# A three-expert mixture kernel: warm-up, unsplit early rows, one-batch products, gate products and DRAM layouts changed together

**Profiler page.** How to read it: one execution, slowest core, us unless ns; L and a number is a source line. 1 busy time by engine, 2 the same in 40 slices (tenths; PEclk the granted TensorE clock), 3 DMA queues, 4 the chain that set the end, 5 groups by cost and what they waited for, 6 DMA issues and landing times.

```text
span 104.0 us, 1744 instructions; the slowest of 8 cores (98.7 to 104.0 us)
## 1 busy us (share of the span) xinstructions
PE 94.4 (91%) x638; PEld 81.7 (79%) x638; DVE 47.1 (45%) x100; ACT 43.4 (42%) x109; POOL 23.0 (22%) x26
## 2 busy tenths in 40 slices
PE   6506999999999999999999999799999999999870
PEld 1003358888888899899999999696599999999870
DVE  0029699989330200855432451343032410289991
ACT  5022469320911362794242558441059210269300
POOL 5005340379630000282070000000000000037220
PEclk9985589999999999999999999976999999999997
DMA  1769900019999999999999895000000000000023
GB/s 21 109 117 390 358 33 0 0 41 331 290 268 306 296 366 325 322 350 353 322 332 352 316 385 240 3 0 0 0 0 0 6 0 0 0 9 0 0 91 111
DMA packets 4024, 16.74 MB, mean 161 GB/s; under 512 B 688, under 2 KB 1584, under 8 KB 2480
## 3 DMA queue, kind: packets, MB, share of 16 engines
q0 software_dynamic: 1440, 10.49, 30.3%
q1 hardware_dynamic: 2432, 6.10, 18.4%
q10 hardware_dynamic: 144, 0.05, 0.3%
HBM read 16.11 MB, written 0.52 MB: 160 GB/s over the span
## 4 chain that ended last, share of the span: by engine, by line
PE 74%; DVE 10%; DMA 7%; ACT 3%; issue 2%; ACTq 1%; SPq 0%
PE hid L322 22%; PE hid L333 16%; PE out_bank L343 16%; DMA raw<-swi_in 7%; PE job_bank L352 7%; PE job_bank L343 6%; PE job_bank L391 4%; PE job_bank L455 2%; DVE h_lo L627 2%; ACT wo_hi L531 2%; DVE last L799 2%; DVE acc L791 2%; DVE acc L804 1%; ACTq L213 1%; DVE acc L793 1%
## 5 line engine op out<-in xcount | busy, mean ns | idle before, releaser
L627 DVE SCALAR_TENSOR_TENSOR h_lo<-hid,h_hi 128x256 fp32r<-128x256 f32 (+1 forms) x32 | 15.4, 489 | 22.4 <-ACT h_hi L519 22.3
L519 ACT ACTIVATE h_hi<-hid 128x256 fp32r<-128x256 f32 (+1 forms) x32 | 13.9, 437 | 23.6 <-PE hid L322 21.0
L333 PE MATMUL hid<-xs_raw,raw 128*128 128x128 f32 (+1 forms) x128 | 18.1, 275 | 0.8 <-ACT h_plain L519 0.7
L333 PEld LDWEIGHTS hid<-xs_raw,raw 128*128 128x128 f32 x128 | 16.5, 191 | 1.7 <-ACT h_plain L519 1.0
L343 PE MATMUL out_bank<-h_hi,wo_hi 128*128 128x256 f32 (+1 forms) x40 | 13.5, 339 | 0.3 <-DVE h_lo L627 0.3
L343 PE MATMUL out_bank<-h_lo,wo_hi 128*128 128x256 f32 (+1 forms) x40 | 13.0, 326 | 0.0
L343 PE MATMUL out_bank<-h_hi,wo_lo 128*128 128x256 f32 (+1 forms) x40 | 13.0, 326 | 0.0
L519 ACT ACTIVATE h_plain<-hid 128x128 f32<-128x128 f32 (+1 forms) x32 | 7.1, 255 | 11.6 <-PE hid L333 11.6
L267 POOL DMA_INDIRECT raw<-wi_in,row_of x5 | 5.5, 1100 | 23.7 <-PE job_bank L352 18.7
L333 PE MATMUL hid<-x_raw,raw 128*128 128x512 f32 x8 | 6.3, 964 | 4.6 <-DMA raw<-swi_in 4.6
L322 PE MATMUL hid<-x_hi,wiB_hi 128*128 128x256 f32 x32 | 9.9, 308 | 0.0
(11 more groups left out here) (102 smaller groups left out, 177.7 us busy)
## 6 DMA issues: line engine op xcount, KB each, us to landing
raw<-swo_in SPq DMA_DIRECT2D x2, 512.0 KB, 7.9
raw<-swi_in SPq DMA_DIRECT2D x1, 1024.0 KB, 9.3
raw<-swo_in SPq DMA_DIRECT2D x1, 1024.0 KB, 13.6
g_sb<-g_in SPq DMA_DIRECT2D x1, 768.0 KB, 18.7
x_raw<-x_in SPq DMA_DIRECT2D x2, 256.0 KB, 6.9
raw<-swi_in SPq DMA_DIRECT2D x1, 512.0 KB, 8.5
raw<-swi_in SPq DMA_DIRECT2D x2, 128.0 KB, 7.4
raw<-swi_in SPq DMA_DIRECT2D x1, 256.0 KB, 7.7
```

Source lines behind the costliest of these rows:

```text
L333: mm = pe.matmul(hid[s % HIDS][:, 0:n], w[:, o:o + P], x[:, c, x0:x0 + n], start=(c == 0), stop=(c == DC - 1))
L519: act.activation(to[:, s % FC, o:o + n], hid[s % HIDS][:, 0:n], ACT.Relu).then_inc(h_hi_done, 1)
L627: dve.scalar_tensor_tensor(out=h_lo[:, f, 0:n], in0=hid[s % HIDS][:, 0:n], scalar=0.0, in1=h_hi[:, f, 0:n].bitcast(F32), op0=ALU.max, op1= ...
```

**Timings so far.**

| what | value |
|---|---|
| median of 3 runs | 105.56 us (105.25 to 114.59) |
| profiled execution, its own time | 106.05 us |
| span of its slowest core (of 98.7 to 104.0 over the cores) | 104.0 us |
| PE busy | 94.4 us, 91% |
| DVE / ACT / POOL busy | 47.1 / 43.4 / 23.0 us |
| share of the chain of waits: PE / DVE / DMA / ACT | 74% / 10% / 7% / 3% |
| read from HBM | 16.11 MB |

**Reference program.**

```python
# x: (64 batches, 64 tokens, 256), label: (64,), wi (5,256,1024), wo (5,1024,256),
# swi (2,256,1024), swo (2,1024,256), g1 (768,256), g2 (256,3); all float32
s0 = relu(x @ swi[0]) @ swo[0]                 # shared expert 0, "A"
s1 = relu(x @ swi[1]) @ swo[1]                 # shared expert 1, "B"
h  = relu(einsum('bsd,bdf->bsf', x, wi[label]))
eo = einsum('bsf,bfd->bsd', h, wo[label])      # the expert of each batch's label
gate_in = concatenate([eo[:, 0], s0[:, 0], s1[:, 0]], axis=-1)
w  = softmax(relu(gate_in @ g1) @ g2, axis=-1)
out = x + eo * w[:, 0] + s0 * w[:, 1] + s1 * w[:, 2]
```

**Modification.**

- Warm-up: four products of a 128x128 tile of ones instead of two of a single column.
- Expert A: four plain float32 steps instead of two; its first weights come in five pieces (`WIA_ENDS`), and the second half of x is loaded through ACT's queue.
- The row numbers for the gathers are computed before the splitting work on DVE; POOL no longer computes remainders.
- Expert B's weights are loaded directly behind A's; the gather of the last one-batch job goes into the buffers of BIG as soon as BIG's weights have been split.
- The two one-batch jobs swap operands in the first product: x is held in the array and 512 columns of weights stream through it, the two jobs in two column groups, 2 steps in place of 16; ACT copies the result out, PE transposes it, and two relus of 512 columns follow.
- Gate: the six g1 products of 256 columns go into four column groups of 32; DVE copies the parts out and a product with `fold` adds them. The logits come one step later.
- The first half of the output gets its expert-A term on DVE, the second on POOL (before: the other way round); x, shared weights and output lie in DRAM as one contiguous block per transfer.

```diff
-PLAIN = 2
+PLAIN = 4
+WIA_ENDS = (0, 1, 2, 4, 6, 8)
+PLAIN_PIECE = (0, 1, 2, 2)
-WARMUP = 2
-B0 = FC * (1 + JOBS)
+WARMUP = 4
+PAIR0_STEP = FC * (1 + JOBS - len(PAIR))
+PAIRH = 2
+B0 = PAIR0_STEP + 2 * PAIRH
-        raw_job = [raw[4:6], raw[6:8], raw[0:2], raw[4:6], raw[6:8]]
+        raw_job = [raw[4:6], raw[6:8], raw[0:2], raw[4:6], raw[0:2]]
...
+            sp.dma_start(x_raw[:, 0], x_in[0]).then_inc(x_loaded[0], 16)
+            for i in range(len(wiA_loaded)):
                 load_wiA(i)
...
-            sp.wait_ge(gathered[1][1], 16)
+            sp.dma_start(raw_B[0][:, :], block_of(swi_in[1], 0, WCOL)).then_inc(wB_loaded[0], 16)
+            sp.dma_start(raw_B[1][:, :], block_of(swo_in[1], 0, WCOL)).then_inc(wB_loaded[1], 16)
...
-            for c in range(DC):
-                pool.wait_ge(x_hi_done, c + 1)
-                pool.tensor_tensor(x_lo[:, c], x_raw[:, c], x_hi[:, c].bitcast(F32), ALU.subtract).then_inc(x_lo_done, 1)
-            pool.wait_ge(w_hi_done, A_WI + 2)
-            pool.tensor_tensor(wi_lo[:, LATE:], raw_A[0][:, LATE:], wi_hi[:, LATE:].bitcast(F32), ALU.subtract).then_inc(late_lo_done, 1)
...
             pool.wait_ge(h_used, job0(1))
             gather(3)
-            pool.wait_ge(h_used, job0(2))
+            pool.wait_ge(w_lo_done, BIG_WO + 2)
             gather(4)
...
+            def hidden_pair(half):
+                s = PAIR0_STEP + half
+                hid_free(s)
+                to = hid[s % HIDS][:, :].rearrange("p (g q) -> p g q", q=P)
+                for c in range(DC):
+                    for i, n in enumerate(PAIR):
+                        if half == 0 and c == 0:
+                            pe.wait_ge(gathered[n][0], 16)
+                            pe.wait_ge(xs_done, B)
+                        w = raw_job[n][0][:, :].rearrange("p (e g k q) -> p e k g q", e=PAIRH, k=DC, q=P)
+                        x0, _ = tokens(n)
+                        mm = pe.matmul(to[i * S:(i + 1) * S], xs_raw[:, c, x0:x0 + S], w[:, half, c],
+                                       start=(c == 0), stop=(c == DC - 1), skip_group_check=True)
+                mm.then_inc(hid_full, 1)
+            def turn_hidden(half):
+                s = PAIR0_STEP + PAIRH + half
+                hid_free(s)
+                pe.wait_ge(eye_loaded, 16)
+                pe.wait_ge(h_hi_done, PAIR0_STEP + half + 1)
+                for g in range(FC // PAIRH):
+                    o = (half * (FC // PAIRH) + g) * P
+                    t = pe.transpose(hid[s % HIDS][:, g * P:(g + 1) * P], pair_h[:, o:o + P], eye[:, :])
+                t.then_inc(hid_full, 1)
...
-            one = nc.const_aps.tensor(1.0, [P, 1], F32)
+            pe.wait_ge(ones_done, 1)
             for _ in range(WARMUP):
-                pe.matmul(hid[HIDS - 1][0:1, :], one, one.to_broadcast([P, 512]), start=True, stop=True)
+                pe.matmul(hid[HIDS - 1][:, :], ones[:, :], ones[:, 0:1].to_broadcast([P, 512]), start=True, stop=True)
...
+            hidden_pair(0)
+            owed.pop(0)()
+            hidden_pair(1)
+            owed.pop(0)()
+            owed.pop(0)()
+            turn_hidden(0)
+            owed.pop(0)()
+            turn_hidden(1)
...
+            def gate_hidden(j, src):
+                g = j % GROUPS
+                return pe.matmul(job_bank[0][g * GROUP:(g + 1) * GROUP, 0:D], src, g1_sb[:, j, :], start=(j < GROUPS),
+                                 stop=(j + GROUPS >= K3 * DC), tile_position=(0, g * GROUP), skip_group_check=True)
...
+            def gate_fold():
+                pe.wait_ge(parts_kept, 1)
+                for m in range(DC):
+                    mm = pe.matmul(gh[m], gate_part[:, m * P:(m + 1) * P], fold[:, :], start=(m == 0), stop=True,
+                                   skip_group_check=True)
                 mm.then_inc(gate_pe, 1)
...
                 if s == B0 + FC + 2:
+                    gate_fold()
+                if s == B0 + FC + 3:
                     gate_logits()
...
             count_labels()
-            take_labels(0, 2)
+            take_labels(0, JOBS)
+            name_rows()
+            for c in range(DC):
+                dve.wait_ge(x_hi_done, c + 1)
+                dve.tensor_tensor(x_lo[:, c], x_raw[:, c], x_hi[:, c].bitcast(F32), ALU.subtract).then_inc(x_lo_done, 1)
             lower(A_WI)
...
-            add_last(0, (0, 1)).then_inc(half_summed, 1)
+            ordered(add_last(0, (0, 1)))
...
+            dve.tensor_tensor(share, share, by_token(s_out, 0), ALU.add).then_inc(half_done, 1)
+            dve.wait_ge(pool_step, 3)
```

More of the change, by code:

```diff
@@ L50 @@
 SMALLTOK = 2 * S
-PLAIN = 2
+PLAIN = 4
+WIA_ENDS = (0, 1, 2, 4, 6, 8)
+PLAIN_PIECE = (0, 1, 2, 2)
 LAG = 4
+GROUP = 32
+GROUPS = P // GROUP
 HIDS = 4
@@ L65, in job0, with chunk_of @@
     return FC * (1 + n)
+def chunk_of(s):
+    return (s - B0) % FC if s >= B0 else s % FC
 def is_split(s):
@@ L134, in build @@
         h_plain = sb("h_plain", [P, FC, SMALLTOK])
-        pair_out, eye = sb("pair_out", [P, D]), sb("eye", [P, P])
+        pair_h, pair_out, eye = sb("pair_h", [P, F]), sb("pair_out", [P, D]), sb("eye", [P, P])
+        fold, gate_part = sb("fold", [P, B]), sb("gate_part", [P, D])
         e_slots = sb("e_slots", [P, DC, SLOTS * S])
@@ L138, in build @@
         s_out = sb("s_out", [P, DC, TOK])
-        s_first = sb("s_first", [P, DC, B])
+        s_first = sb("s_first", [P, DC, GROUP])
         last = sb("last", [P, HALVES, DC, HTOK])
@@ L170, in build @@
         gathered = [[sem(f"wi{n}_gathered"), sem(f"wo{n}_gathered")] for n in range(JOBS)]
-        wiA_loaded = [sem(f"wiA_loaded{i}") for i in range(PLAIN + 2)]
+        wiA_loaded = [sem(f"wiA_loaded{i}") for i in range(len(WIA_ENDS) - 1)]
         meta_loaded, g_loaded, eye_loaded = sem("meta_loaded"), sem("g_loaded"), sem("eye_loaded")
@@ L196, in build, with block_of @@
             PIECES += [(src, hi, lo, 0, H), (src, hi, lo, H, WCOL)]
-        LATE = WCOL - 2 * DC * P
         A_WI, A_WO, BIG_WI, BIG_WO, B_WI, B_WO = range(0, len(PIECES), 2)
-        PIECE_LOADED = wiA_loaded[PLAIN:] + woA_loaded + [w for w in (*gathered[BIG], *wB_loaded) for _ in range(2)]
+        PIECE_LOADED = wiA_loaded[-2:] + woA_loaded + [w for w in (*gathered[BIG], *wB_loaded) for _ in range(2)]
+        def block_of(w, a, b):
+            return w[P * a:P * b].rearrange("(p n) -> p n", p=P)
         def tokens(n):
@@ L228, in _ @@
         def _(sp):
-            ends = [f * DC * P for f in range(PLAIN + 1)] + [H, WCOL]
             def load_wiA(i):
-                a, b = ends[i:i + 2]
-                sp.dma_start(raw_A[0][:, a:b], swi_in[0, :, a:b]).then_inc(wiA_loaded[i], 16)
-            for c in range(DC):
[L235 to L238, removed]
+                a, b = (f * DC * P for f in WIA_ENDS[i:i + 2])
+                sp.dma_start(raw_A[0][:, a:b], block_of(swi_in[0], a, b)).then_inc(wiA_loaded[i], 16)
+            sp.dma_start(x_raw[:, 0], x_in[0]).then_inc(x_loaded[0], 16)
+            for i in range(len(wiA_loaded)):
                 load_wiA(i)
             for i in range(2):
-                sp.dma_start(raw_A[1][:, i * H:(i + 1) * H], swo_in[0, :, i * H:(i + 1) * H]).then_inc(woA_loaded[i], 16)
-            sp.wait_ge(gathered[1][1], 16)
+                sp.dma_start(raw_A[1][:, i * H:(i + 1) * H], block_of(swo_in[0], i * H, (i + 1) * H)).then_inc(woA_loaded[i], 16)
+            sp.dma_start(raw_B[0][:, :], block_of(swi_in[1], 0, WCOL)).then_inc(wB_loaded[0], 16)
+            sp.dma_start(raw_B[1][:, :], block_of(swo_in[1], 0, WCOL)).then_inc(wB_loaded[1], 16)
+            sp.wait_ge(gathered[BIG][1], 16)
             sp.dma_start(eye[:, :], eye_in).then_inc(eye_loaded, 16)
-            sp.dma_start(raw_B[0][:, :], swi_in[1]).then_inc(wB_loaded[0], 16)
-            sp.dma_start(raw_B[1][:, :], swo_in[1]).then_inc(wB_loaded[1], 16)
+            sp.dma_start(fold[:, :], fold_in).then_inc(g_loaded, 16)
+            sp.wait_ge(gathered[PAIR[1]][1], 16)
             sp.dma_start(g1_sb[:, :, :], g1_in.rearrange("p (j n) -> p j n", n=D)).then_inc(g_loaded, 16)
             sp.dma_start(g2_sb[:, :, :], g2_in.rearrange("p (m k) -> p m k", k=K3)).then_inc(g_loaded, 16)
-            sp.wait_ge(half_done, 1)
-            sp.dma_start(out[:, :, 0:HTOK], acc[:, :, 0:HTOK]).then_inc(stored, 16)
             for m in range(DC):
                 sp.wait_ge(out_done, 1 + m)
-                sp.dma_start(out[:, m, HTOK:TOK], acc[:, m, HTOK:TOK]).then_inc(stored, 16)
+                sp.dma_start(out[1, m], acc[:, m, HTOK:TOK]).then_inc(stored, 16)
             sp.wait_ge(stored, 16 * (1 + DC))
@@ L316, in hidden_split @@
             def hidden_split(s, hi, lo, xhi, xlo, x0, n):
-                f = s % FC
+                f = chunk_of(s)
                 hid_free(s)
@@ L377, in project_B @@
             def project_B(s, chunks=range(DC)):
-                f, half = s % FC, (s - B0) // FC
+                f, half = chunk_of(s), (s - B0) // FC
```

(84 more changed lines are left out.)

60 lines of the change are left out of this document (27 added, 33 removed).

**Predicted.** TensorE, busy 91% of the span, was taken to bound the kernel. Gains of 2 and perhaps 0.5 us at the start, 4.7 in the one-batch jobs and 0.3 at gate and end sum to 7.5: 105.6 - 7.5 = 98.1 us, range 95.2 to 101.5.

**After the run.** New time over old: 1.026, so slower.

The changed kernel takes 108.23 us (median of 10 runs, 107.63 to 109.41). The ratio to the kernel before is 1.026, with an interval of 1.021 to 1.031: slower by 2.6%. The ratio leaves out executions of either kernel in which some cores were disturbed; in the kernel before these stand near 114 us and raise its plain median over 10 runs to 107.98. In a later call the changed kernel took 108.08 us, ratio 1.016 (1.009 to 1.022): slower again, by less.

What follows compares the result with a forecast made beforehand.

Steps and rivals of the forecast that it cites:

- What shortens TensorE's own work before the tail comes off the end: Whole kernel: TensorE is busy 91% of the span, so cutting its work ahead of the tail shortens the run.
- The way to the other side: Half clock through four plain steps (12.6 us, not 9.05) and again in the one-batch stage: 108 us; chance of slower 0.04.
- Start: Expert A's first four steps: 9.05 us become 7.0, 2 us gained, perhaps 0.5 more from smaller, earlier loads.
- One-batch jobs: Stage of the two one-batch jobs: 13.4 us become about 8.7 with operands swapped, 4.7 us gained.
- Gate: g1 products: 1.68 + 0.79 us become two rounds of 0.44 and a short fold, 1.3 us gained on TensorE.
- VectorE's sums set the end: Kernel's end: logits come 1.4 us later and VectorE's sums follow, so gate and end together gain about 0.3 us.
- The sum of 7.5 us: Whole change: the gains of start, one-batch jobs and gate together, taking 105.6 us to 98.1.

**Why the prediction was wrong.**

**Main cause.** The prediction was 98.1 us, measured were 108.2 us. The change did take the work and the waits off TensorE, and then TensorE lost a fifth of its clock: on all eight cores, in each of 16 executions, the granted clock fell from 1.00 to 0.81 at 10 to 13 us and stayed there to the end (means 0.82 to 0.84, where the profiled execution of the kernel before has 0.945 to 1.000). In a variant with a pause of about 1 us added, where some pairs of cores were spared, the spared cores took 96.3 us and the others 107.0: the low clock costs 10.7 us, more than the 7.5 us that the whole change was to bring.

**What brings it down.** This stays open in part. On one chip two variants of the change differ clearly: with the old warm-up and four plain steps 16 of 24 core pairs lost their clock, with the dense warm-up and two plain steps 2 of 16. That points to the two further plain steps, which also close a pause near 10 us. The dense warm-up isn't needed (16 of 24 without it) and isn't enough (3 of 16 in the kernel before). On a second chip every variant was struck: the changed kernel in 16 of 16 pairs, with a pause of about 1 us behind its second plain step in 21 of 28, with two plain steps and fast products in the pause in 24 of 24; the kernel before in 1 of 44. On a third chip none was struck much: two plain steps in 0 of 24, the same with the old warm-up in 5 of 32, the changed kernel with the gathers and expert B's loads put back late in 4 of 32. On the first and the third the changed kernel itself was not run, so how much of this is the chip's was not separated.

The traces narrow it down. The pause is no safe remedy: on three cores the clock fell 0.4 to 0.8 us after TensorE had gone idle in it. And a fuller DMA did not bring the early falls: the DMA engines are as busy up to 11 us with the transfers put back late (share 0.90 from 10 to 11 us, mean of the cores) as in the changed kernel (0.91), where the clock of five cores falls ahead of that time. Which transfers are under way matters there at most, and that was not tried alone. Nor do unbroken products under full transfers decide it alone: in one execution with the old warm-up cores 3 and 6 both ran without a gap from 7 to 30 us beside a DMA share near 1.0; the clock of core 3 fell near 15 us, that of core 6 stayed at 1.00. The cores of a pair fall together, and core 7, the other of core 6's pair, did have a gap of 0.6 us near 15 us; whether that spared the pair was not tried.

**Step by step.**

- *"What shortens TensorE's own work before the tail comes off the end."* This is the step that failed. It took what work costs from rows at full clock and put a reduced clock for the rest of the run at nothing, without a reason; a fall was weighed only as a half clock in two stages. At 0.81 a split step of 512 columns takes 1.57 us instead of 1.37, one of 256 columns 0.80 instead of 0.72, a plain 128-token step 0.53 instead of 0.45.
- *The way to the other side: the clock at one half through the plain steps, and again in the one-batch stage, 108 us.* The time is met by luck, the mechanism isn't: no half clock stands after the warm-up, and the one-batch stage is not where time was lost. It is a third level, 0.81, from 10 to 13 us on. The range, up to 101.5 us, left it out.
- *Start: four plain steps in 7.0 us behind a dense warm-up.* Right at full clock: with late transfers the four steps took 7.03 us.
- *One-batch jobs: 13.4 us become 8.7.* Right within 0.4 us. In the variant with two plain steps, at full clock, the stage runs from 55.38 to 68.32 us; less four projections and two steps of B (0.91 + 1.62 + 0.72 + 1.43 = 4.7 us) that leaves 8.3 us. At the low clock it is about 10.6.
- *Gate: two rounds of 0.44 us and a short fold, 1.3 us less on TensorE.* At full clock the two rounds take 0.57 and 0.56 us and the fold 0.41, so 2.47 us become 1.54: 0.9 us less.
- *VectorE's sums set the end, which leaves 0.3 us of the gate's gain.* Wrong on the side of caution: TensorE sets the end in the changed kernel, with 0.9 us of VectorE behind it, and does so at full clock too.
- *The sum of 7.5 us.* Close for what it priced: with two plain steps in place of four, all the rest of the change and a full clock, the kernel took 98.55 us, 6.7% faster than before. Part of that closeness is luck, as that kernel starts otherwise than the forecast one; the changed kernel itself was never seen with all cores at full clock.

**A rule for this level of the clock.** The Trainium skill, page "TensorE: Matmul & The Clock Gate", Part 1, describes a peak-current limiter that takes a whole die to 13/16 of the clock (0.8125) once three of its cores run dense products, and that holds while the load lasts. The traces agree in the level, 0.81, and in that it stays to the end. By that rule a kernel whose cores all stream real data should be priced at the low clock from the start. For the kernel before, dense on all cores from 15 us on, that would mostly have been wrong: 119 of its 120 pairs in the three later calls kept 0.93 to 1.00, though 4 of its 10 executions beside the first measurement of the change took 113.2 to 114.7 us, the time that it has with a reduced pair. Nor does the whole die fall: in one execution cores 2 and 3 stood at 0.84 while cores 0 and 1 of the same die (cores 0 to 3) had 0.98 and 0.99, so here the measurement decides for pairs.

**What to carry to other kernels.**

When a change closes TensorE's last gaps on all cores, price it twice, with rows at the full clock and with rows at the reduced one, and look at the granted clock of every core before reading any other row. If the clock is down from an early moment to the end, look for the cause at that moment: what fills DMA or TensorE only later can't have brought it, as here the DMA stretch from 14 to 21 us. The work that closed the gap may be worth less than the gap: two plain steps and a short pause took 98.6 us on one chip and, in executions without a reduced pair, 98.1 and 98.5 on another, the full change 108.2. But a pause alone was no remedy (21 of 28 pairs reduced with four plain steps), and a variant should be run on the same chip as the kernel that it is compared with. And since the time is that of the slowest core, one struck pair costs the whole amount: 5 reduced pairs of 32 put 5 of 8 executions at 107 us or more.

**What the runs showed of the hardware.**

- The reduced clock comes by pairs of cores, and a pair can be struck while the others are not: with the old warm-up, cores 2 and 3 took 105.2 and 106.3 us, the other six 94.1 to 97.2 us in the same execution.
- Once down, it did not come back within the run: 0.81 still stands at 80 to 83 us, where the DMA share is 0.02.
- It can fall while TensorE is idle: in the variant with a pause, on three cores 0.4 to 0.8 us after the last product.
- Products of 256 columns slow down less than the clock: a split step goes from 0.72 to 0.80 us, a factor of 1.11, where 1 / 0.81 is 1.23; one of 512 columns goes from 1.37 to 1.57, a factor of 1.15, and a plain one of 128 tokens from 0.45 to 0.53, 1.18.
- The same kernel shows different shares of reduced pairs: two plain steps had 2 of 16 pairs on one chip and 0 of 24 on another.
